# The sine term of the rotation of local queries and keys as one VectorE instruction that reads the halves of each head in reverse order

### What does this kernel compute?

```python
def rotate_half(x):
    x1, x2 = jnp.split(x, 2, axis=-1)
    return jnp.concatenate([-x2, x1], axis=-1)
...
q = l2norm(q) * qs
k = l2norm(k) * ksc
...
q = q * cos * scale + rotate_half(q) * sin * scale
k = k * cos / scale + rotate_half(k) * sin / scale
```

### What was edited?

The two instructions of the sine term become one. It covers all 512 columns: it writes `turn_b` from first to last column, reads the sine table as it lies, and reads the bank head by head with the order of the two halves reversed (a negative step over the middle one of three dimensions: 8 heads, 2 halves, 32 columns). The bank is marked as read by this instruction. The tables, the tiles and the order of the tasks are the same.

```diff
-                    hh = HEAD // 2
...
-                    def table(term, a, b):
-                        return rope_t[:, 2 * s + term, t, a:b].unsqueeze(1).broadcast_to([P, LHEADS, b - a])
+                    halves = lambda ap: ap.rearrange("p (h two d) -> p h two d", h=LHEADS, two=2)
+
+                    def table(term):
+                        return rope_t[:, 2 * s + term, t, :].unsqueeze(1).broadcast_to([P, LHEADS, HEAD])
...
-                    v.tensor_tensor(heads(turn_a), src, table(0, 0, HEAD), ALU.mult)
-                    tb = heads(turn_b)
-                    v.tensor_tensor(tb[:, :, 0:hh], src[:, :, hh:HEAD], table(1, 0, hh), ALU.mult)
-                    psum.raise_read(v.tensor_tensor(tb[:, :, hh:HEAD], src[:, :, 0:hh], table(1, hh, HEAD), ALU.mult), i, task, c)
+                    v.tensor_tensor(heads(turn_a), src, table(0), ALU.mult)
+                    crossed = halves(psum.bank(i, task, c)[:, :])[:, :, ::-1, :]
+                    sines = rope_t[:, 2 * s + 1, t, :].rearrange("p (two d) -> p two d", two=2).unsqueeze(1).broadcast_to([P, LHEADS, 2, HEAD // 2])
+                    psum.raise_read(v.tensor_tensor(halves(turn_b), crossed, sines, ALU.mult), i, task, c)
```

### What did one profiled run look like?

One profiled execution on the slowest core, in us unless ns is written; L12 is line 12 of the kernel. 1 busy time (PEld: TensorE's weight loads), 2 busy tenths in 40 slices (PEclk: granted clock), 3 DMA queues, 4 the chain that ended last, 5 costly groups with the idle time before them and its releaser, 6 DMA issues.

```text
span 352.6 us, 11457 instructions; the slowest of 8 cores (350.6 to 352.6 us)
## 1 busy us (share of the span) xinstructions
PE 332.0 (94%) x4586; PEld 254.7 (72%) x4586; DVE 298.6 (85%) x853; ACT 200.3 (57%) x363; POOL 130.9 (37%) x137
## 2 busy tenths in 40 slices
PE   8879988889999999899999999899999999899993
PEld 3566766776687758786788877776888777776871
DVE  4799998998898999969988799799788998778464
ACT  3957666364668827346587753344776673544640
POOL 5066786000486770000887630001887710000100
PEclk9989999999999999999999999999999999999997
DMA  7994000000000060011000013000000021010000
GB/s 196 282 301 108 3 3 2 5 2 2 2 3 2 1 164 5 3 30 35 0 3 2 3 32 79 3 2 2 2 3 3 3 58 52 31 33 2 2 2 30
DMA packets 5443, 13.15 MB, mean 37 GB/s; under 512 B 784, under 2 KB 1424, under 8 KB 5136
## 3 DMA queue, kind: packets, MB, share of 16 engines
q1 hardware_dynamic: 5392, 12.43, 13.0%
HBM read 8.18 MB, written 0.52 MB: 25 GB/s over the span
## 4 chain that ended last, share of the span: by engine, by line
PE 64%; DVE 26%; issue 5%; POOL 3%; ACT 1%; DVEq 0%; POOLq 0%; ACTq 0%
PE bank L1301 7%; PE bank L1177 7%; PE bank L1170 7%; PE bank L1269 6%; PE bank L1172 6%; PE bank L1171 6%; DVE bank L1013 4%; PE bank L1316 3%; DVE below L1034 3%; PE bank L1363 3%; PE bank L1289 3%; DVE scratch L1071 2%; PE bank L1401 2%; PE bank L1264 2%; PE bank L1162 2%
## 5 line engine op out<-in xcount | busy, mean ns | idle before, releaser
L778 POOL TENSOR_SCALAR ssc<-ss 128x8 f32<-128x8 f32 x32 | 12.7, 398 | 141.9 <-DVE ss L1078 141.3
L1013 DVE CUSTOM_DVE_ANT_0 bank<-bank,const_tables 128x128 f32<-128x128 f32 (+3 forms) x128 | 58.3, 528 | 0.8 <-PE bank L1224 0.8
L780 POOL TENSOR_TENSOR rnorm<-ssc,minus_half 128x8 f32<-128x8 f32 x32 | 53.9, 1683 | 2.7
L855 ACT ACTIVATE probs<-bank 128x512 f32<-128x512 f32 (+1 forms) x96 | 43.0, 536 | 7.0 <-PE bank L1273 6.8
L1269 PE MATMUL bank<-of_pair 64*128 64x384 f32 (+3 forms) x384 | 44.0, 347 | 0.0
L1301 PEld LDWEIGHTS bank<-Va,probs 128*64 128x64 f32 x1280 | 39.3, 138 | 4.8 <-issue 4.3
L1301 PE MATMUL bank<-Va,probs 128*64 128x65 f32 x1280 | 42.2, 224 | 0.0
L862 ACT ACTIVATE lprobs<-bank 128x512 f32<-128x512 f32 x32 | 17.4, 595 | 37.7 <-PE bank L1289 37.7
L1269 PEld LDWEIGHTS bank<-of_pair 64*128 64x128 f32 x384 | 30.8, 187 | 1.1
L892 ACT ACTIVATE scratch<-bank 128x512 f32<-128x512 f32 x32 | 19.4, 606 | 16.4 <-PE bank L1172 10.6
L1170 PE MATMUL bank<-Lqkv_hi,shifted_hi 128*128 128x512 f32 x48 | 23.1, 482 | 4.0 <-DVE Lqkv_lo L975 3.9
(11 more groups left out here) (148 smaller groups left out, 857.5 us busy)
## 6 DMA issues: line engine op xcount, KB each, us to landing
V_shifted<-Vf SPq DMA_DIRECT2D x4, 520.0 KB, 4.6
V_shifted<-Vf SPq DMA_DIRECT2D x4, 390.0 KB, 6.3
Wqkv_raw<-in_W_qkv SPq DMA_DIRECT2D x6, 256.0 KB, 7.6
Lqkv_raw<-in_wqkv SPq DMA_DIRECT2D x6, 256.0 KB, 9.5
x_res<-in_x SPq DMA_DIRECT2D x4, 256.0 KB, 2.9
rope_t<-in_rope SPq DMA_DIRECT2D x2, 512.0 KB, 7.0
Lw_raw<-in_w SPq DMA_DIRECT2D x2, 341.0 KB, 10.2
Wout_raw<-in_W_out SPq DMA_DIRECT2D x2, 256.0 KB, 8.5
```

Of the source, the lines that this page charges most:

```text
L780: g.tensor_tensor(rnorm[s][:, :], ssc[:, :], minus_half[:, :], ALU.pow).then_inc(rnorm_ready.sem, 1)
L855: psum.raise_read(a.activation(probs[j][:, at:at + n], psum.bank(i, task, (u, j))[:, 0:n], ACT.Exp, scale=float(HEAD) ** -0.5), i, task, ( ...
L1013: ins = v.tensor_tensor_reduce(psum.bank(i, task, (u, j))[:, at:at + n], psum.bank(i, task, (u, j))[:, at:at + n], future[:, SEQ - n:SEQ], ...
```

### How long did it take before?

| | us |
|---|---|
| median of 3 runs | 355.08 |
| the runs | 355.0, 377.94, 355.08 |
| the profiled execution, its own time | 354.75 |
| span of its slowest core (core 0) | 352.6 |
| spans of all cores | 350.6 to 352.6 |
| VectorE busy on core 0 | 298.6 |
| TensorE busy on core 0 | 332.0 |

### What did the forecast say?

TensorE (94% busy) and VectorE (85%) were both taken as nearly full, VectorE 26% of the chain; 354.75 less 11 x 0.072 = 0.79 gave 353.96, with the median's offset 354.29; forecast 354.2 us, 8-in-10 range 352.5 to 356.0.

### What happened to the run time?

Run time stayed within half a per cent, down by 0.35%.

The changed kernel took 353.68 us (median; 352.86 to 354.94 but for one execution), the kernel before 354.94 in the same job. The ratio is 0.9965, with a 95% interval of [0.9958, 0.9973]: 1.26 us or 0.35% less. Executions in which the cores of one die got a lower clock, and in the traces such cores, are left out of the ratios and of all that follows; without them the two medians are 353.62 and 354.92 us.

A forecast was written before the change was run, and what follows sets the result against it.

The forecast's parts named there:

- The price of the instruction: Sine term: one 512-column instruction occupies VectorE 0.595 us where the pair took 0.667, saving 0.072 us a task.
- rival 4: Line 1075, 32 times: VectorE walks the negative step slowly, 355.5 to 363.1 us; chance 0.11 together with rival 5.
- rival 5: Sine term: view walked as two passes or two instructions left, 355.9 to 357.4 us; chance 0.11 together with rival 4.
- Which tasks count: Of 32 sine pairs 12 lie on the path, one worth nothing; eleven, between 17 and 170 us, give 0.79 us.
- rival 1: TensorE or GpSimd ends last in the same stretch and swallows the gain: 354.6 us, or 355.1 if none stays; chance 0.13.
- 16 tasks: Slow reversed walk at GpSimd's 1281 ns: 16 tasks taken as on the path, 8.3 us more, 363.1 us.
- The other parts: Waits, tables, planner and other engines' issue unchanged; bank's read mark 0.07 us earlier; off-path tasks' 0.072 us becomes VectorE idle time.
- The offset that the sum added for the runs shown: 0.33 us added because the runs' median, 355.08, lies above the profiled execution's 354.75; it lifts 353.96 to 354.29.
- VectorE's busy time: VectorE over the whole kernel: busy time falls by 32 x 0.072 = 2.3 us, to 296.3 us.
- Rival 2: All VectorE instructions count in full, 0.143 us a task: 353.2 us, or 350.2 with all 32 on the path; chance 0.05.
- Rival 3: A shorter wait for `Lqkv_lo` near 20 us spares every core the fall to 1.2 GHz: 352.3 us; chance 0.05.

The follow-up runs named there:

- the padded kernel: The changed kernel plus one semaphore increment nobody reads behind each sine instruction, so queue entries keep their earlier numbers: 354.06 us, ratio 0.997 to the kernel before.
- the doubled term: The changed kernel with the sine instruction issued twice, first into a buffer nobody reads, queue entries as before: 368.16 us, ratio 1.0382.

### Why the prediction held, and where it did not see

- **The price of the instruction.** Forecast: the pair occupies 0.667 us, its replacement 0.595, 0.072 saved a task. Measured: 0.67 and 0.60 by starts; over all 32 tasks and eight cores the saving is 0.066. Mean 680 to 683 ns where 687 within 5 was said: the cosine term has 686 to 688, the sine term is some 5 ns below it in each kernel, reversed or forward. Why is open.
- **The negative step** (rival 4) costs nothing, and the edit does what it says (rival 5 has fallen too): one group of 32, 821 instructions.
- **Which tasks count.** Eleven of 32 were to give 0.79 us, and the padded kernel, in which only the instruction differs, gained 0.88 (interval 0.5 to 1.6). The total is right, the places are not, so a part of the hit is luck. The first 54 us were to give seven pairs, 0.5 us. Its eight tasks save 0.06 to 0.07 us each, but four of them are lost at 44 us, and some 0.25 is left. This is rival 1 in part: the argument against it set the gain against TensorE's 1.5 us of idle time in the whole stretch, and at the place that counts there was no slack. From 52.7 to 202.2 us the padded kernel gained 0.43 where four pairs were to give 0.29, from there to 300.9 us 0.08 where none was expected, and with the last row 0.17, which the two clocks of the last products blur.
- **An addition** counted more often than the saving. Of the 19.2 us of the doubled term 12.8 to 14.1 reached the end, because 0.60 us a task makes VectorE the last one where it wasn't. So my estimate of 16 tasks under rival 4 was too low; 21 to 23 would have been the figure.
- **"The other parts"** is the other step that missed. It priced 32 instructions fewer by their time alone and let only 0.07 us of idle time follow in the tasks off the path. Taking them out also moves all later entries of VectorE's queue against the boundaries of 128. Two holds went, two on the path came, one of them with a collision, together some 0.3 us gained. The time, 353.68 beside the forecast 354.2, holds this with a sign that was chance: with 37 entries in front the same edit gives 354.41, with 31 it gives 353.27. The offset that the sum added for the runs shown (355.08) was 0.14 too high against the 354.94 of the later runs; with the shift this is most of the 0.5.
- **VectorE's busy time** was to be 296.3 us; it is 297.5 (297.2 on core 0). With 31 in front, without the collision, the median of the cores is 296.6 in place of 297.2, so the collision holds some 0.6 us of the miss; 32 times the 0.006 us by which a task saves less than forecast are another 0.2.
- **Rival 1**, the gain swallowed: in part, at 44 us and later between tasks. 32 x 0.066 = 2.1 us went from the instructions, and 0.88 of them reached the end. **Rival 2**, all instructions in full: the pairs' starts rule it out again, as the next operation starts 0.08 us before the 0.68 are over. The Trainium skill's sentence on the drain (VectorE: DVE Perf Modes, section "The DRAIN you can't avoid") would have had the sums start at 30.28; they start at 30.20. The same section adds that a next operation that nothing holds back (it has a rule for which are held) starts earlier, and these rows agree with that.
- **Rival 3**, the clock: the wait became 2.59 us (2.61 forecast), and core 0's clock from 20 to 25 us stayed at 0.66. One core of eight in after (core 4, 350.0 us) was spared the fall to 1.2 GHz, two of eight in before (350.6 and 350.8). The slowest core has it in either kernel.

### What carries over to other kernels?

A small edit of an engine's instruction stream has two prices: its time, and the places to which it moves everything behind it. Where a difference of a few tenths of a per cent matters, compare start by start along the program before crediting it to the edit, and keep the number of queue entries equal to see the edit alone. The chain of waits gives the total worth of a small saving roughly, here 0.79 for 0.88, but not its places: idle time of the other engine in a stretch is no slack at the place where the two meet. It does not give the worth of an addition: doubling the instruction cost nearly twice the share of tasks that the chain has.

### What did the runs show of the hardware that was not expected?

- Where the entry of VectorE's queue at 58 + 128 k is a wait at which the engine stands, the next instruction starts 0.35 us later than elsewhere (0.40 to 0.44 us behind the wait, in place of 0.04 to 0.08). Behind other entries nothing shows. Six entries more or less at the front moved these holds to predicted places, four of the five, and the kernel by 1.14 us. Semaphore increments and waits count as entries. That the hold is the fetch of the next 8 KB (q14, one packet behind each) is an inference from the times of the packets and was not tried by itself.
- VectorE's product with two SBUF inputs (`lT_lo`) and GpSimd's product (`kn`) hold each other up: 0.83 us for VectorE's where it starts 0.45 us ahead of the other, 1.58 where it starts 0.01 behind it, 0.75 where they are apart. GpSimd's takes 1.05 where it is first and 1.29 where it is second.
- TensorE's last four products take 0.66 us on some cores and 1.11 on others of the same execution, by the granted clock in them (1.00 and 0.50).
- A step backwards between runs of 32 columns in a PSUM bank is free for VectorE: 680 to 683 ns reversed, 681 forward.
- The best version is the edit with 31 idle entries in front: 353.27 us, 0.5% below before and 0.4 us below the change alone, although the intervals of these two ratios still meet, at 0.996. It depends on the exact number of entries ahead of each wait, so any later edit undoes it.
